# The first mix ahead of the last value products, and the output bias and two batches' lag sums on GpSimd

### What is the reference?

```python
corr = irfft(rfft(q) * conj(rfft(k)), n=L)
mean_value = corr.mean(axis=(1, 2))
_, index = top_k(mean_value.mean(axis=0), 6)
tmp_corr = softmax(mean_value[:, index], axis=-1)
for i in range(6):
    agg = agg + take(v, (pos + index[i]) % L, axis=-1) * tmp_corr[:, i][:, None, None, None]
x = x + tanh(g_xattn[0]) * (agg @ Wo.T + bo)
...
x = x + tanh(g_ffn[0]) * ffn(layernorm(x))    # 2 shared experts, 8 routed ones, 2 of them for each row
```

### What does the change do?

The first mix stands ahead of the last two value products on TensorE. The value bias product (`valuebias`) moves ahead of the last band product. The bias rows and the four products of ones with them are gone: VectorE multiplies the bias by the gate, and GpSimd adds it to the residual rows of each batch. GpSimd also makes the lag sums of batches 2 and 3. The banks of the first two mixes, the order of the weight pieces on ScalarE and VectorE, and VectorE's order of evacuations and mixed rows change with that.

```diff
@@ -128,7 +128,6 @@
         csum = r5[:, small5:small5 + KD * B].rearrange("p (k b) -> p k b", k=KD)
         bvb = r5[:, small5 + 8:small5 + 8 + KD * P].rearrange("p (k m) -> p k m", k=KD)
         craw = r6[:, 0:B * L].rearrange("p (b j) -> p b j", b=B)
-        bobs = region(1)[:, 2 * KD * 6 * P:2 * KD * 6 * P + B * D].rearrange("p (b d) -> p b d", b=B)
         circ = r5[:, 0:B * SKEW].rearrange("p (b j) -> p b j", b=B)
         o6 = B * L
         ubias = r6[:, o6:o6 + D]
@@ -157,7 +156,7 @@
         tot, rep, pen, cm = (rows[:, i] for i in range(4))
         crow = hf[0:B, :]
         sml = gates[0:B, 4:8]
-        gplus, gminus, spread, diag = sums[:, 0:4], sums[:, 4:8], sums[:, 8:12], sums[0:B, 12:16]
+        gplus, gminus, diag = sums[:, 0:4], sums[:, 4:8], sums[0:B, 12:16]
         top8 = rstd[0:B, 0:2, :].rearrange("p a b -> p (a b)")
 
         rtf = rt[:, :].bitcast(F32)
@@ -204,7 +203,7 @@
         names = ("x_in0 x_in1 x_in2 x_in3 w_in w2_in b_in ctx_in0 ctx_in1 ctx_in2 ctx_in3 bvb_ready small_in const_ready prod_done wkq_ready zbias_done zbias_ready v1_done wvo_done ubias_done wvo_ready "
                  "z_done z_taken xn_first xn_ready xnt_done xnt_taken band_done band_taken u_done u_taken csum_done "
                  "band_out0 band_out1 band_out2 band_out3 skew_in0 skew_in1 skew_in2 skew_in3 gsum_done chain crow_ready crow_out circ_ready mix_done x2_ready "
-                 "sb_ready circ_in0 circ_in1 circ_in2 circ_in3 gb_ready norm_req z_half xnt_half band_half u_half xnt_more exp_req diag_ready sums_done sums_ready bobs_ready gate_done "
+                 "sb_ready circ_in0 circ_in1 circ_in2 circ_in3 gb_ready norm_req z_half xnt_half band_half u_half xnt_more exp_req diag_ready sums_done res_ready circ_more gate_done "
                  "rstd_req pool_chain newton_done norm_lead norm_first norm_ready yn_out0 yn_out1 xt_done xt_high xt_taken scaled base_done raw_done sig_req "
                  "sig_done disp_req disp_done slots_ready place_ready table_ready tok_clear tok_out tok_in "
                  "piece_in0 piece_in1 piece_in2 piece_in3 piece_in4 piece_in5 piece_in6 piece_in7 piece_high piece_low "
@@ -274,7 +273,12 @@
 
         def mixbank(b):
 
-            return (4, 6, 2, 6)[b]
+            return (2, 4, 2, 6)[b]
+
+        def lagged(b, j, w):
+
+            a = craw[:, b, :]
+            return bass.AP(a.tensor, a.offset + L - 1 - j, [a.ap[0], [-1, w]])
 
         def combines(m):
 
@@ -368,7 +372,8 @@
 
             for p in range(FRONT, PIECES_ALL):
                 if p == FRONT + SHORT:
-                    sp.wait_ge(s.circ_ready, 3 * B)
+                    sp.wait_ge(s.circ_ready, 3 * 2)
+                    sp.wait_ge(s.circ_more, 3 * 2)
                 piece(p)
 
             def store(i, j):
@@ -480,11 +485,17 @@
             for b in range(1, B):
                 normalised(b)
 
-
             pool.wait_ge(s.gb_ready, 1)
-            pool.wait_ge(s.sums_ready, 1)
             for b in range(B):
-                pool.tensor_scalar(bobs[:, b, :], bob, spread[:, b:b + 1], 2.0 / P, ALU.mult, ALU.mult).then_inc(s.bobs_ready, 1)
+                tb = slice(b * TB, (b + 1) * TB)
+                pool.tensor_tensor(xres[:, tb, :], xres[:, tb, :], bob.rearrange("p (a d) -> p a d", a=1).to_broadcast([P, TB, D]),
+                                   ALU.add).then_inc(s.res_ready, 1)
+
+            for b in (2, 3):
+                pool.wait_ge(circ_in[b], 16)
+                pool.tensor_tensor(circ[:, b, 0:2 * P], lagged(b, 0, 2 * P), lagged(b, 2 * P, 2 * P), ALU.add).then_inc(s.circ_more, 1)
+                pool.tensor_tensor(circ[:, b, 2 * P:4 * P], lagged(b, 2 * P, 2 * P), lagged(b, 0, 2 * P), ALU.subtract).then_inc(s.circ_more, 1)
+                pool.tensor_tensor(circ[:, b, 4 * P:5 * P], lagged(b, 0, P), lagged(b, 2 * P, P), ALU.subtract).then_inc(s.circ_more, 1)
             pool.wait_ge(s.norm_lead, 2)
             pool.wait_ge(s.norm_first, 2)
             store(0)
@@ -631,6 +642,7 @@
                 xntjob(2 * b + 1)
                 if b:
                     bandjob(b - 1)
+            valuebias()
             bandjob(B - 1)
 
             keybias()
@@ -649,30 +661,26 @@
             for b in range(B - 1):
                 gsumjob(b)
             gsumjob(B - 1).then_inc(s.gsum_done, 1)
-            valuebias()
-
-            for q in range(NT // 2):
+
+            for q in range(6):
                 ujob(q)
                 if q == 4:
                     softmaxsums()
 
             def mixjob(b):
 
-                if b < 2:
-                    pe.wait_ge(s.u_taken, 2 * B)
-                    pe.wait_ge(s.const_ready, 4)
-                elif b == 3:
-                    pe.wait_ge(s.x2_ready, TB * 2)
+                pe.wait_ge(s.u_taken, 2 * (b + 1))
+                if b == 1:
+                    pe.wait_ge(s.u_taken, 2 * 3)
+                elif b == 2:
+                    pe.wait_ge(s.x2_ready, TB)
                 bank = mixbank(b)
-                pe.wait_ge(s.bobs_ready, b + 1)
-                mm(ps[:, bank, :], ones, bobs[:, b:b + 1, :].to_broadcast([P, 2, D]),
-                   start=True, stop=False, skip_group_check=True)
                 for h in range(2):
                     u01, u0, u1 = (u[:, b * TB + 2 * h + m:b * TB + 2 * h + e, :] for m, e in ((0, 2), (0, 1), (1, 2)))
                     c1, c0 = (circ[:, b, (2 * h + j) * P:(2 * h + j + 1) * P] for j in range(2))
                     c1n = circ[:, b, 4 * P:5 * P] if h else c1
-                    pe.wait_ge(s.circ_ready, 3 * b + 1 + 2 * h)
-                    mm(ps[:, bank + h, :], c0, u01.rearrange("p n d -> p (n d)"), start=h > 0, stop=False, skip_group_check=True)
+                    pe.wait_ge(s.circ_ready if b < 2 else s.circ_more, 3 * (b % 2) + 1 + 2 * h)
+                    mm(ps[:, bank + h, :], c0, u01.rearrange("p n d -> p (n d)"), start=True, stop=False, skip_group_check=True)
                     mm(ps[:, bank + h, 0:D], c1, u1.rearrange("p n d -> p (n d)"), start=False, stop=False, skip_group_check=True)
                     mm(ps[:, bank + h, D:2 * D], c1n, u0.rearrange("p n d -> p (n d)"), start=False, stop=True,
                        skip_group_check=True).then_inc(s.mix_done, 1)
@@ -742,7 +750,7 @@
                 for t in range(TB):
                     if opens and t % 2 == 0:
                         if m == 0:
-                            pe.wait_ge(s.x2_ready, TB)
+                            pe.wait_ge(s.x2_ready, TB * 2)
                         elif m == UNITS_A:
                             pe.wait_ge(s.yr_taken, TILES + CR)
                         else:
@@ -768,6 +776,8 @@
                 last.then_inc(s.t_done, 1)
 
             mixjob(0)
+            for q in range(6, NT // 2):
+                ujob(q)
             mixjob(1)
             xtpair(0, 0)
             xtpair(0, 1)
@@ -955,13 +965,13 @@
             uhalf(0)
             act.wait_ge(s.exp_req, 1)
             act.activation(crow[:, P - 1:SKEW - 1], cm, ACT.Exp, bias=sml[:, 1:2], scale=1.0 / D, accum_out=sml[:, 2:3]).then_inc(s.crow_ready, 1)
+            for p in range(RING, RING + SHORT):
+                high(p)
             uhalf(1)
             uhalf(2)
-            for p in range(RING, RING + SHORT):
+            for p in range(RING + SHORT, FRONT):
                 high(p)
             uhalf(3)
-            for p in range(RING + SHORT, FRONT):
-                high(p)
 
             act.activation(gates[:, 10:11], gates[:, 3:4], ACT.Gelu)
 
@@ -1193,6 +1203,9 @@
             v.wait_ge(s.gate_done, 1)
             v.tensor_scalar(gates[:, 0:1], gates[:, 3:4], 1.0 / (SC * SC), None, ALU.mult)
             link(v.tensor_scalar(gates[:, 1:2], gates[:, 3:4], 1.0 / SC, None, ALU.mult))
+            v.wait_ge(s.ubias_done, 1)
+            link(v.tensor_tensor(bob, bob, ps[:, 7, 0:D], ALU.add))
+            v.tensor_scalar(bob, bob, gates[:, 2:3], None, ALU.mult).then_inc(s.gb_ready, 1)
             v.wait_ge(s.const_ready, 4)
             link(v.tensor_reduce(selE, identf[:, :].rearrange("p (n e) -> p e n", e=NE), AX, ALU.add))
             link(v.tensor_tensor(trine, tri[:, :].rearrange("p (n e) -> p n e", e=NE),
@@ -1209,34 +1222,26 @@
             link(v.scalar_tensor_tensor(out=cm, in0=rep, scalar=1e30, in1=ps[0:B, 0, :], op0=ALU.subtract, op1=ALU.min))
             link(v.reduce_max(sml[:, 3:4], cm, AX))
             v.tensor_scalar(sml[:, 1:2], sml[:, 3:4], -1.0 / D, None, ALU.mult).then_inc(s.exp_req, 1)
-            v.wait_ge(s.ubias_done, 1)
-            v.tensor_tensor(bob, bob, ps[:, 7, 0:D], ALU.add).then_inc(s.gb_ready, 1)
             uevac(0)
             v.wait_ge(s.crow_ready, 2)
             v.tensor_scalar(diag, identf[0:B, 0:B], sml[:, 2:3], None, ALU.mult).then_inc(s.diag_ready, 1)
+            for p in range(RING, RING + SHORT):
+                low(p)
             uevac(1)
             v.wait_ge(s.sums_done, 1)
```

(30 more changed lines are left out.)

### What does the profiler show before the change?

How to read it: one execution, slowest core, us unless ns; L and a number is a source line. 1 busy time by engine, 2 the same in 40 slices (tenths; PEclk the granted TensorE clock), 3 DMA queues, 4 the chain that set the end, 5 groups by cost and what they waited for, 6 DMA issues and landing times.

```text
span 506.5 us, 10538 instructions
## 1 busy us (share of the span) xinstructions
PE 479.4 (95%) x3702; PEld 368.6 (73%) x3702; DVE 267.2 (53%) x594; ACT 263.6 (52%) x517; POOL 158.1 (31%) x266
## 2 busy tenths in 40 slices
PE   5999988999989999999999999999999999999993
PEld 4567664576656666678999888898889987776662
DVE  3865779977559998755332322322333222224655
ACT  1547151367447898876445555544555445446440
POOL 2560010288400787541122111112100011006772
PEclk9999998999989999999999999999999999999998
DMA  7923641224212586451111111111101111003443
GB/s 203 368 97 93 207 135 55 84 90 132 70 44 63 163 289 195 144 161 32 43 43 53 54 43 63 44 43 51 56 31 42 45 53 34 22 24 94 146 146 125
DMA packets 31824, 49.14 MB, mean 97 GB/s; under 512 B 5916, under 2 KB 16188, under 8 KB 31776
## 3 DMA queue, kind: packets, MB, share of 16 engines
q1 hardware_dynamic: 25040, 36.85, 22.7%
q0 software_dynamic: 5072, 11.47, 7.9%
q10 hardware_dynamic: 1664, 0.15, 0.2%
HBM read 37.79 MB, written 10.66 MB: 96 GB/s over the span
## 4 chain that ended last, share of the span: by engine, by line
PE 80%; DVE 9%; DMA 3%; issue 2%; POOL 2%; ACT 2%; SPq 0%; POOLq 0%; DVEq 0%
PE ps L814 21%; PE ps L831 21%; PE ps L732 12%; PE ps L752 11%; PE ps L623 3%; PE ps L606 3%; DMA xres<-in_x 2%; PE ps L767 2%; DVE xres L1419 2%; PE ps L577 1%; POOL rt L524 1%; DVE hs L1277 1%; PE ps L675 1%; DVE wr L1155 1%; ACT hs L986 1%
## 5 line engine op out<-in xcount | busy, mean ns | idle before, releaser
L1277 DVE SCALAR_TENSOR_TENSOR hs<-ps,hs 128x512 f16<-128x512 f32 (+1 forms) x156 | 100.1, 643 | 199.4 <-ACT hs L986 199.4
L983 ACT ACTIVATE ps<-ps 128x512 f32<-128x512 f32 (+1 forms) x156 | 84.8, 544 | 108.2 <-PE ps L732 61.3
L814 PE MATMUL ps<-rt,wr 128*128 128x256 f16 (+1 forms) x1104 | 121.8, 257 | 2.6 <-issue 2.5
L986 ACT ACTIVATE hs<-ps 128x512 f16<-128x512 f32 (+1 forms) x156 | 87.2, 559 | 63.5 <-PE ps L831 61.3
L831 PE MATMUL ps<-wr,hs 128*128 x936 | 116.8, 273 | 0.0
L814 PEld LDWEIGHTS ps<-rt,wr 128*128 x1104 | 98.2, 98 | 16.4 <-issue 4.9
L831 PEld LDWEIGHTS ps<-wr,hs 128*128 128x128 f16 x936 | 89.1, 98 | 11.8
L516 POOL DMA_INDIRECT rt<-yn_d,gidx x39 | 37.6, 965 | 175.4 <-PE ps L767 167.2
L504 POOL DMA_INDIRECT tok_d<-tok,place x32 | 36.9, 1153 | 41.2 <-DVE place L1376 31.8
L752 PE MATMUL ps<-wr,hs 128*128 128x256 f16 x384 | 48.3, 276 | 0.5 <-DVE xres L1419 0.5
L752 PE MATMUL ps<-ws,hs 128*128 128x256 f16 x384 | 46.4, 273 | 1.7 <-DVE xres L1419 1.4
(11 more groups left out here) (224 smaller groups left out, 429.2 us busy)
## 6 DMA issues: line engine op xcount, KB each, us to landing
stage<-in_W SPq DMA_DIRECT2D x48, 256.0 KB, 3.3
wr<-in_W SPq DMA_DIRECT2D x32, 256.0 KB, 3.8
yslot_d<-stage SPq DMA_DIRECT2D x16, 256.0 KB, 2.1
xres<-in_x SPq DMA_DIRECT2D x4, 512.0 KB, 10.9
wr<-in_ctxT SPq DMA_DIRECT2D x4, 512.0 KB, 11.1
yn_d<-wr POOLq DMA_DIRECT2D x4, 512.0 KB, 3.6
out_y<-xres SPq DMA_DIRECT2D x3, 512.0 KB, 3.3
band_d<-wr SPq DMA_DIRECT2D x4, 320.0 KB, 2.2
```

The lines of the kernel that those rows point to most:

```text
L814: last = mm(ps[:, n % RH, f * cols:(f + 1) * cols], wtile(w, a, k, (FU * g + f) * P, P), xst[:, j % RR, c, k, 0:cols], start=(m == 0), sto ...
L983: act.activation(ps[:, n % RH, 0:cols], ps[:, n % RH, 0:cols], ACT.Gelu, scale=1.0 / (SC * SC)).then_inc(s.g_ready, 1)
L986: act.activation(hs[:, n % RH, 0, 0:cols], ps[:, n % RH, 0:cols], ACT.Copy, scale=SC).then_inc(s.hi_done, 1)
L1277: v.scalar_tensor_tensor(out=hs[:, n % RH, 1, 0:cols], in0=ps[:, n % RH, 0:cols], scalar=SC, in1=hs[:, n % RH, 0, 0:cols], op0=ALU.mult, o ...
```

### How long did it take before?

| what | us |
|---|---|
| time, median of 3 runs (505.35 to 510.14) | 507.4 |
| the profiled execution's own time | 508.22 |
| span of its trace | 506.5 |
| PE busy (share of the span) | 479.4 (95%) |
| DVE busy | 267.2 (53%) |
| ACT busy | 263.6 (52%) |
| POOL busy | 158.1 (31%) |
| value products on PE, first start to last end | 54.48 to 69.31 |
| first mix starts | 71.30 |
| fourth mix starts | 92.14 |
| first `down` of the feed-forward part starts | 99.03 |

### Faster or slower?

Run time went up by 0.88%.

The kernel got slower. Six runs of it lie between 509.39 and 513.87 us with a median of 513.14; six of the kernel before have a median of 508.0. The ratio is 1.0088, with a 95% interval of 1.0055 to 1.0122.

The account below looks back on a forecast made before the run. The prediction took TensorE to bound the kernel where the change acts. 9.3 us (earlier feed-forward start) + 0.9 (fourth mix) - 1 (gated bias) gave about 9 us, from 507.4 to 498.4 us, range 494.5 to 503.0.

Parts of the forecast that it names:

- TensorE bounds the stretch, and two waits for VectorE are there to be won: From the value products on: TensorE busy except waits of 2.00 us before the first mix, 2.25 us before the first transposes.
- the first feed-forward product starts at 80.2 us instead of 89.55: After the third mix: bias products removed, first mix started earlier and norm chain wait almost closed bring it 9.3 us forward.
- the clock loss closes: Behind the 2.25 us wait: granted clock of 0.80 was to recover as that wait almost closes.
- the third mix was said to lose another 1.5 us: Third mix on TensorE: loses about 1.5 us because VectorE makes its lag sums only after the transposed rows.
- GpSimd's new work takes 2.2 us for each 1024 columns and ends long before it is needed: GpSimd's 4 x 1024 columns: 2.2 us per 1024, early enough unless two-operand adds are several times dearer.
- The strongest way to the other side: GpSimd's residual rows or lag sums come late, mixed rows wait, TensorE idles and drops its clock: 510 us.
- 1 us for the gated bias ahead of the splits: VectorE before the softmax: making the gated bias ahead of the weight splits costs 1 us.
- What follows moves up as a block: Work behind the mixes: bound by TensorE, so it all starts earlier together and keeps the gain of about 9 us.

### Why was the prediction wrong: a free engine was not free of the other one?

**Main cause.** The change has GpSimd add the output bias to the residual rows in four two-operand adds of 128x1024 elements, 9.76 us in a row, at the moment at which VectorE enters the stretch that the softmax chain waits for. Beside them VectorE's product of 128x128 elements took 2.25 us instead of 0.29, its scaled copy of 128x64 took 2.22 instead of 0.20, and four weight splits took 6.74 instead of 2.50. The softmax chain (the operations of VectorE that choose the lags and prepare their softmax) started at 63.40 instead of 54.56, TensorE waited 7.22 us for the evacuation of the first value products (the move out of the accumulator memory) that stands behind it, and its granted clock was 0.50 (1.2 GHz) from 65 to 70 us. Shown from both sides: with the adds left out, the changed kernel took 500.68 us instead of 513.14, which is 0.985 of the kernel before; with such adds alone put into the old kernel, that one took 515.82 us, 1.014 of it.

The Trainium skill, in "SBUF — State Buffer", section "Who interferes with whom", says that VectorE and GpSimd share a pair of ports, and that an operation of VectorE with two SBUF inputs and one of GpSimd that reads SBUF exclude each other for the whole instruction. The trace agrees for the two-operand adds: the product ends at 52.04 and the first add at 51.89, the scaled copy at 54.29 and the second add at 54.24, and each of the two slow splits ends 0.55 us behind an add. The same section says that a reduction never contends, and neither does an operation with at most one input in SBUF, outside the modes that take both pairs of ports, which a scaled copy can enter. The trace agrees here too: in the old kernel with the adds, the reduction beside the first add took 0.38 us as before, and with three adds moved beside operations that read from the accumulator memory, four mixed rows took 2.92 us, against 2.91 without adds. It differs for a one-operand multiplication of GpSimd of the same size, put in place of the adds in one run: six of eight splits ran at 0.68 to 0.69 us while multiplications of 2.77 to 3.27 us ran, so there the measurement decides, and the exclusion was not by whole instructions.

Point by point:

- *TensorE bounds the stretch, and two waits for VectorE are there to be won.* Right for the old kernel. With the adds left out the two were 0.35 and 0.93 us instead of 2.00 and 2.25. In the changed kernel a third one of 7.22 us stands ahead of both, and there VectorE bounds the stretch.
- *Without four bias products and with the first mix ahead of the last value products, the first feed-forward product starts at 80.2 us instead of 89.55, the clock loss closes.* Right as a sum of what it counted: without the adds it started at 80.80, and the clock was full there. One reading beside it was counted twice: the third mix was said to lose another 1.5 us besides its slow bias product, but 1.6 us are the loss of both together (5.88 us against 4.30 for the fourth mix with its bias product). The time forecast for this mix did not use it. In the changed kernel itself the first feed-forward product started at 90.22, because everything ahead of it began 8.8 us late.
- *GpSimd's new work takes 2.2 us for each 1024 columns and ends long before it is needed.* The size was right (2.34 us), and so was the end (59.3 us, used from 77.8 on). **This is the step that failed**: it asked only when GpSimd's result is needed, not what GpSimd's operation does to VectorE while it runs. The strongest way to the other side was looked for in late rows of GpSimd; the rows came in time, and the loss came from VectorE, whose operations took 8.2 us longer beside the adds. The lag sums that GpSimd took over do the same on a smaller scale: beside them VectorE's own three lag sums of batch 1 took 0.73, 0.94 and 0.54 us, against 0.42, 0.42 and 0.28 for batch 0 (read from the kernel without the adds).
- *1 us for the gated bias ahead of the splits.* Nearly right: with the adds left out, the softmax chain started 0.7 us later than before (55.24 against 54.56).
- *What follows moves up as a block.* Wrong by 3 us. From the first `down` product to the router products it took 27.8 us before and 30.7 us after, and also with the adds left out. TensorE got shorter and VectorE did not: from the first transposes to the first `down` TensorE takes 13.3 us instead of 16.6, but from the same transposes to batch 1's statistics VectorE takes 12.35 us, and took 12.51 before: the last value evacuation came into its list where the lag sums of two batches went out. So with the first `down` at the same time GpSimd begins to normalise batch 1 at 100.51 instead of 97.26; the last transposes then wait 1.25 and 0.42 us for GpSimd's rows, and an `up` waits 0.61 us for VectorE. With the statistics moved ahead of two splits (510.97 us) the stretch took 30.2 us and the waits for GpSimd stayed at 1.7: GpSimd began 0.95 us earlier, but lost 0.69 us of it in two small products that now ran beside these splits. So this loss is located in the trace, but no run removed it.

The forecast had 9.2 us won at the first `down` and nothing lost behind it. For the kernel without the adds the sum closes: 9.3 us earlier at the first `down` (89.72 against 99.03), 3.0 us lost behind it, and 1.7 us won by the clock at about 143 us (in the old kernel's trace a `down` and an `up` took 2.44 and 2.21 us there, with a granted clock of 0.69 from 142 to 146 us, against 1.47 and 1.46 at full clock): 8.0 us, and the spans differ by 8.1. The last term is not one of the change: it is a clock drop in that one execution. Such drops also leave something open: the profiled executions of the kernels before and after differ by 1.9 us, the medians by 5.1. Times of the old kernel lie from 505.4 us (mean granted clock 0.997) to 510.6 us (0.984), and how much of the 5.1 us is the 3 us behind the first `down` and how much is clock was not separated.

### What carries over to other kernels?

Before work is given to an idle GpSimd, read what VectorE does in the same microseconds: here a two-operand add of GpSimd stopped operations of VectorE with two operands in SBUF, and a scaled copy with one, so its time was paid on VectorE's list, and if that list leads to the critical path, the add is on it too. Put such adds beside stretches in which VectorE reads from the accumulator memory: with three of the four adds moved to such a stretch, the same change took 504.05 us, 0.991 of the kernel before. And when a stage is pulled forward, check the serial helper chain of the next stage as well; it doesn't come forward by itself.

### What did the runs show of the hardware that I had not expected?

- A VectorE product of 128x128 elements (0.29 us) takes 2.25 us when it meets an add of GpSimd of 2.34 us; even a scaled copy of 128x64 elements with one SBUF operand goes from 0.20 to 2.22 us.
- It works the other way too: an add of 128x1024 elements that came while VectorE was in two weight splits took 2.91 us instead of 2.35, and the splits kept their length; a product of 128x4 elements beside a split took 0.56 us instead of 0.19.
- Whether GpSimd reads one operand or two mattered much to VectorE: beside four adds its operations took 8.2 us longer in all. Beside four multiplications with one operand they took 2.3 us longer, although these took GpSimd 11.95 us and the adds 9.76. The multiplications were measured in one run.
